# Value products of an attention kernel: one pass over 128 keys against two half passes over 64 keys, and the order of the work between the scores

### What does this kernel compute?

```python
# x: (2, 8192, 1024); 16 heads of 64; page-causal mask with pages of 16 tokens; 8 latent keys that all see
x = x + attn(layernorm(x)); x = x + experts(layernorm(x))

def attn(x):
    q, k, v = rope(x @ Wq), rope(x @ Wk), x @ Wv            # per head
    k_full, v_full = concat(k, lat_k @ W_lk), concat(v, lat_v @ W_lv)
    scores = einsum('bhtd,bhsd->bhts', q, k_full) / 8
    mask: tpos[s] < (t // 16 + 1) * 16, latents always
    return einsum('bhts,bhsd->bhtd', softmax(scores), v_full) @ W_out

def experts(x):
    top-2 of 8 by softmax of x @ Wg; sum of weight * (silu(x @ W1[e]) * (x @ W2[e])) @ W3[e]
```

### What does the change do?

1. Each value product A is cut in two by keys. The stationary operand has 64 partitions instead of 128. In turn 0, head 0 takes keys 0 to 63 on rows 0 to 63 of the array and head 1 keys 64 to 127 on rows 64 to 127; in turn 1 the sides are swapped. Matmuls of the two heads alternate. There are twice as many of them, each of 65 moving columns as before.
2. Accumulators: each head has a bank of its own (before, each bank held two query blocks of both heads); the readers' layouts follow.
3. A wait for the last product is put where the turn changes.
4. The scheduler: A items have a turn; a change between 64-row work (S, A) and 128-row work (fills) is charged 96 ns; a change of turn has to be 330 ns behind the last A; value products have a low rank while a run of fills is under `CONT` ns and fewer than `BACKLOG` wait; work does not begin within `START` ns of the next scores if it needs a change to 128 rows. Halves need no longer go in the order of the units.
5. Waits for a half wait for both of its turns, by counts in the new order.

```diff
--- before.py
+++ after.py
@@ -43,6 +43,10 @@
 NPT = 3
 NVA = 8
 SLACK = 400
+CONT = 1100
+BACKLOG = 6
+START = 200
+HOLD = 15
 
 GROUPS = [range(4, 8), range(8, 12), range(12, 16)]
 PITCH = 4612
@@ -243,7 +247,7 @@
         old = []
         if s >= NKV:
             co, jo = SEGS[s - NKV]
-            old = [(("A", NUMBER["key", co, 8 * jo + 6], 1), 200)]
+            old = [(("A", NUMBER["key", co, 8 * jo + 2 * k], h, turn), 200) for k in range(4) for h in (0, 1) for turn in (0, 1)]
         need = [(("KS", 2 * j + n, p // 2), 5000) for n in range(2)]
         need += [(("VS", 2 * j + n, p // 4), 5000) for n in range(2)]
         put(("SL", s), "SP", 120, *old, *need)
@@ -282,7 +286,7 @@
             put(previous, "PE", n / 2.4 + 5, *cost)
             more = []
             if kind == "key" and KEYN[u] >= NPB:
-                more = [(("A", KEYU[KEYN[u] - NPB], h), 220)]
+                more = [(("A", KEYU[KEYN[u] - NPB], h, turn), 220) for turn in (0, 1)]
             raw = 93 if kind == "key" and (kb + h) // 4 < NRAW else 0
             put(("E", u, h), "ACT", n * 1.667 + 59 + raw, (previous, 213), *more)
             slot[h] = ("E", u, h)
@@ -292,29 +296,27 @@
             final = u == last_unit(c) and FINAL[c]
             for h in (0, 1):
                 after = [(("M", u, h), 200) if kb >= 16 * i else (("E", u, h), 338)]
-                if h == 1:
-                    after.append((("A", u, 0), 0))
-                elif KEYN[u]:
-                    after.append((("A", KEYU[KEYN[u] - 1], 1), 0))
-                if kb == 8 * j0 and c and h == 0:
+                if c:
                     after.append((("AC", c - 1), 150))
                 if final and h == 1:
                     after.append((("E", NUMBER["lat", c - p % 4, 0], 0), 338))
                     after += [(("LVE", 0), 150), (("LVE", 1), 150)]
-                put(("A", u, h), "PE", (2 * (n // 128) + (8 if final and h else 0)) * 29.8, *after)
+                for turn in (0, 1):
+                    put(("A", u, h, turn), "PE", (n // 128 + (4 if final and h else 0)) * 31 + 4, *after)
             if u == last_unit(c):
                 more = []
+                halves = [(x, 230) for x in job if x[0] == "A" and UNITS[x[1]][1] == c]
                 if not FIRST[c]:
                     more.append((("PL", c), land))
                 elif not FINAL[c] and PARTN[c] >= NPT:
                     co = PARTS[PARTN[c] - NPT]
                     more.append((("AD", co), 0) if FINAL[co] else (("PS", co), 5000))
                 if c in PARTN:
-                    put(("AC", c), "DVE", 750, (("A", u, 1), 230), *more)
+                    put(("AC", c), "DVE", 750, *halves, *more)
                 if FINAL[c]:
                     P = FINAL_OF[c]
                     own = ("AD" if c in PARTN else "AC", c)
-                    put(own, "DVE", 1100, *([(("AC", c), 60)] if c in PARTN else [(("A", u, 1), 230)]), *([(("N", P - 2, 0), 200)] if P >= 2 else []))
+                    put(own, "DVE", 1100, *([(("AC", c), 60)] if c in PARTN else halves), *([(("N", P - 2, 0), 200)] if P >= 2 else []))
                     fill("N", (P,), 260, ("NM", P), "DVE", 500, (own, 150))
 
     put(("WO",), "POOL", 900, *[(done("QP", i, 3, 1), 200) for i in range(4)])
@@ -367,12 +369,16 @@
     fills = 0
     going = partner = None
     mode = None
+    side = flip = run = 0
     late = {"ST": 6000}
     number = {x: n for n, x in enumerate(job)}
     for x in job:
         if not left[x]:
             ready[job[x][0]].append(x)
     never = float("inf")
+
+    def rows(x):
+        return 64 if x[0] in ("S", "A") else 128
 
     def push(t):
         nonlocal count
@@ -395,6 +401,11 @@
                         best = (0, nxt)
                     else:
                         room = turn + SLACK - now
+                        waiting = [x for x in ready[e] if x[0] == "A" and at[x] <= now]
+                        backlog = len(waiting)
+                        oldest = max([number[x] for x in waiting], default=0) - 100000
+                        if waiting:
+                            oldest = max(number[x] for x in waiting) - HOLD
                         for x in ready[e]:
                             if x[0] == "S":
                                 continue
@@ -406,10 +417,20 @@
                                         continue
                                 elif going != x[:-1]:
                                     continue
-                            if job[x][1] + (96 if mode == "S" else 0) > room and x[0] not in ("N",):
+                            if x[0] == "A" and x[3] != side and now < flip:
+                                push(flip)
                                 continue
-                            if best is None or rank[x] < best[0]:
-                                best = (rank[x], x)
+                            begin = mode == 64 != rows(x)
+                            if job[x][1] + (96 if mode != rows(x) else 0) > room and x[0] != "N":
+                                continue
+                            if begin and turn < now + START and x[0] != "N":
+                                continue
+                            r = rank[x]
+                            if x[0] == "A":
+                                behind = x[3] != side and number[x] < oldest
+                                r = (5 if mode == 128 and run < CONT and backlog < BACKLOG else 0.5 if behind else 1, r[1])
+                            if best is None or r < best[0]:
+                                best = (r, x)
                 else:
                     for x in ready[e]:
                         if at[x] > now:
@@ -425,9 +446,11 @@
                 begun[x] = now
                 ns = job[x][1]
                 if e == "PE":
-                    now_mode = "S" if x[0] == "S" else "F"
-                    ns += 96 if now_mode != mode else 0
-                    mode = now_mode
+                    ns += 96 if rows(x) != mode else 0
+                    run = ns + (run if rows(x) == mode else 0)
+                    mode = rows(x)
+                    if x[0] == "A":
+                        side, flip = x[3], now + ns + 330
                     if x[0] == "S":
                         ahead += 1
                     name = x[:-1]
@@ -533,6 +556,17 @@
         if x[0] == "S":
             slot_before[x[1:]] = held[x[2]]
             held[x[2]] = ("E", *x[1:])
+
+    begins, ended, nth_half = {}, {}, {}
+    for x in order["PE"]:
+        if x[0] == "A":
+            c = UNITS[x[1]][1]
+            nth_half[x[1:]] = len(nth_half) + 1
+            begins.setdefault(c, x)
+            ended[c] = nth_half[x[1:]]
+
+    def added(u, h):
+        return max(nth_half[u, h, 0], nth_half[u, h, 1])
 
     rates = [x for x in order["ACT"] if x[0] in ("RS", "RSQ")]
     rate_n = {x: n + 1 for n, x in enumerate(rates)}
@@ -744,7 +778,7 @@
                     p = CHAINS[c][1]
                     if s >= NKV:
                         co, jo = SEGS[s - NKV]
-                        sp.wait_ge(S["p_a"], nth["A", NUMBER["key", co, 8 * jo + 6], 1])
+                        sp.wait_ge(S["p_a"], max(added(n, h) for n in (NUMBER["key", co, 8 * jo + 2 * k] for k in range(4)) for h in (0, 1)))
                     for n in (rot_n["K", 2 * j, p // 2], rot_n["K", 2 * j + 1, p // 2]):
                         sp.wait_ge(S[f"st_k{n % 2}"], 32 * (n // 2 + 1))
                     for n in (vst_n[2 * j, p // 4], vst_n[2 * j + 1, p // 4]):
@@ -966,6 +1000,7 @@
 
             pe.wait_ge(S["ld_c"], 48)
             pe.wait_ge(S["g_ms"], 5)
+            halves = []
             for x in order["PE"]:
                 kind = x[0]
                 if kind in FILLS:
@@ -1065,13 +1100,15 @@
                                           qsl[64 * hd:64 * (hd + 1), c % NQS, cols(u)])
                     m.then_inc(S["p_s"], 1)
                 elif kind == "A":
-                    u, h = x[1:]
+                    u, h, turn = x[1:]
                     what, c, kb = UNITS[u]
                     i, p, j0, j1 = CHAINS[c]
                     s, slot = seg_of(u), KEYN[u] % NPB
                     last = FINAL[c] and u == last_unit(c) and h == 1
-                    if kb == 8 * j0 and h == 0 and c:
+                    if x == begins[c] and c:
                         pe.wait_ge(S["d_acc"], nth["AC", c - 1])
+                    if halves and halves[-1][3] != turn:
+                        pe.wait_ge(S["p_a"], len(halves))
                     if last:
                         pe.wait_ge(S["a_exp"], nth["E", NUMBER["lat", c - p % 4, 0], 0])
                         pe.wait_ge(S["d_lv"], 2)
@@ -1079,18 +1116,20 @@
                         pe.wait_ge(S["d_mask"], nth["M", u, h])
                     else:
                         pe.wait_ge(S["a_exp"], nth["E", u, h])
-                    for hd in range(2):
-                        for qb in range(first_col(u) // 128, 4):
```

(34 more changed lines are left out.)

### Where does the old version spend its time?

One profiled execution on the slowest core, in us unless ns is written; L12 is line 12 of the kernel. 1 busy time (PEld: TensorE's weight loads), 2 busy tenths in 40 slices (PEclk: granted clock), 3 DMA queues, 4 the chain that ended last, 5 costly groups with the idle time before them and its releaser, 6 DMA issues. The chain is left out here.

```text
span 2480.8 us, 64825 instructions; the slowest of 8 cores (2434.7 to 2480.8 us)
## 1 busy us (share of the span) xinstructions
PE 2170.5 (87%) x27556; PEld 1379.0 (56%) x27564; DVE 1174.5 (47%) x2086; ACT 1598.3 (64%) x1950; POOL 371.2 (15%) x526
## 2 busy tenths in 40 slices
PE   3589778999999999999999998659899999999970
PEld 1234234444344444444444444349899999999970
DVE  3577556334314444324445443455546445534536
ACT  0036257999898899888888889315455665555540
POOL 2211101110201010101011101042211111111105
PEclk8889889999999999999999999859999999999995
DMA  9965957555437334547344437148788888888889
GB/s 169 187 207 165 219 172 218 154 151 160 137 108 174 104 107 148 176 119 169 113 119 130 159 111 163 52 132 155 150 145 141 150 148 146 139 141 148 135 245 319
DMA packets 162702, 383.75 MB, mean 155 GB/s; under 512 B 33776, under 2 KB 51568, under 8 KB 159728
## 3 DMA queue, kind: packets, MB, share of 16 engines
q0 software_dynamic: 72704, 193.76, 40.6%
q1 hardware_dynamic: 89712, 185.84, 24.4%
HBM read 431.63 MB, written 77.96 MB: 205 GB/s over the span
## 5 line engine op out<-in xcount | busy, mean ns | idle before, releaser
L1266 ACT ACTIVATE prob<-ps 128x1024 bf16<-128x1024 f32 (+3 forms) x1024 | 854.2, 877 | 150.9 <-PE ps L1064 103.5
L1064 PE MATMUL ps<-qsl,kseg 64*128 64x512 bf16 (+3 forms) x2560 | 453.2, 357 | 38.5 <-ACT prob L1266 22.4
L1605 DVE TENSOR_TENSOR hid<-hid,ps 128x1024 bf16<-128x1024 bf16 x256 | 312.7, 1222 | 318.4 <-ACT hid L1288 318.4
L1084 PE MATMUL ps<-vseg,prob 128*128 128x65 bf16 x8704 | 451.3, 195 | 8.4 <-DVE prob L1396 5.8
L1084 PEld LDWEIGHTS ps<-vseg,prob 128*128 128x128 bf16 x8704 | 331.4, 98 | 227.5 <-issue 170.6
L1288 ACT ACTIVATE hid<-ps 128x1024 bf16<-128x1024 f32 x256 | 262.2, 1024 | 270.7 <-PE ps L1188 270.7
L1064 PEld LDWEIGHTS ps<-qsl,kseg 64*128 64x128 bf16 x2560 | 121.3, 93 | 423.5 <-issue 328.0
L1016 PE MATMUL ps<-xb,wk_sb 128*128 128x512 bf16 x1024 | 295.6, 395 | 30.7 <-DVE rot_sb L1379 13.2
L1036 PE MATMUL ps<-wv_sb,xb 128*128 128x512 bf16 x1024 | 292.5, 389 | 19.3 <-DVE rot_sb L1379 13.6
L1182 PE MATMUL ps<-xtm,ring 128*128 128x0 bf16 x4096 | 274.9, 221 | 22.8 <-DVE xtm L1587 12.8
L1266 ACT ACTIVATE prob<-ps,rate 128x1024 bf16<-128x1024 f32 (+1 forms) x256 | 265.2, 1088 | 38.7 <-PE ps L1064 22.3
(11 more groups left out here) (167 smaller groups left out, 1450.4 us busy)
## 6 DMA issues: line engine op xcount, KB each, us to landing
ring<-wuvy POOLq DMA_DIRECT2D x192, 512.0 KB, 6.4
vseg<-v_scr SPq DMA_DIRECT2D x160, 260.0 KB, 4.2
kseg<-k_scr SPq DMA_DIRECT2D x160, 256.0 KB, 3.2
xs<-xr SPq DMA_DIRECT2D x64, 512.0 KB, 5.7
v_scr<-vsb POOLq DMA_DIRECT2D x32, 520.0 KB, 4.1
xb<-xt POOLq DMA_DIRECT2D x16, 1024.0 KB, 15.5
k_scr<-rot_sb POOLq DMA_DIRECT2D x128, 128.0 KB, 5.5
x<-xr SPq DMA_DIRECT2D x16, 512.0 KB, 4.6
```

The costliest lines, as they stand in the source:

```text
L1064: m = pe.matmul(pS[h][:, hd, cols(u)], kseg[64 * hd:64 * (hd + 1), s % NKV, k0:k0 + 128], qsl[64 * hd:64 * (hd + 1), c % NQS, cols(u)])
L1084: m = pe.matmul(pA[:, qb // 2, 130 * (qb % 2) + 65 * hd:130 * (qb % 2) + 65 * (hd + 1)], prob[:, slot, h, hd, 128 * qb:128 * (qb + 1)], vs ...
L1266: a.activation(out, pS[h][:, :, cols(u)], AF.Exp, scale=scale).then_inc(S["a_exp"], 1)
L1605: v.tensor_tensor(part, part, ps[2 * (u % 2) + 1][:, :, :], ALU.mult).then_inc(S["d_h"], 1)
```

### What were the times without the change?

| | |
|---|---|
| time, median of 3 runs | 2,493.26 us (2,486.3 to 2,502.47) |
| the profiled execution | 2,482.61 us; span 2,480.8 us on the slowest core |
| spans of the cores | 2,434.7 to 2,480.8 us |
| TensorE matmul busy | 2,170.5 us (87%), 27,556 instructions |
| TensorE weight load busy | 1,379.0 us (56%), 27,564 instructions |
| ScalarE busy | 1,598.3 us (64%) |
| VectorE busy | 1,174.5 us (47%) |
| GpSimd busy | 371.2 us (15%) |

### Faster or slower?

New time over old: 0.983, so faster.

| | before | after |
|---|---|---|
| time, median | 2,492.53 us (2,486.3 to 2,502.47) | 2,448.69 us (2,445.81 to 2,451.45) |
| ratio of the times | | 0.983 (95%: 0.9802 to 0.9858) |
| spans of the cores, profiled execution | 2,434.7 to 2,480.8 us | 2,384.6 to 2,448.4 us |
| first scores to last value product, mean of 8 cores | 1,400.7 us | 1,361.5 us |
| from there to the end, mean of 8 cores | 912.1 us | 909.2 us |

The kernel is 44 us faster, half of the 88 us that were forecast, and nearly all of that lies in the attention stage (39 us). The last two lines of the table are read from the starts of the matmuls in the traces.

What follows compares the result with a forecast made beforehand. The prediction took the tensor engine as the tightest engine of the attention stage. Its terms, -105 us for passages and +15 us for changes of row half, gave -90 us and 2,405 us, range 2,335 to 2,485.

Steps and rivals of the forecast that it cites:

- Passages between 64-row and 128-row work: Attention stage, tensor engine: each switch between 64-row and 128-row matmuls costs about 0.10 us; fewer switches save 105 us.
- A pair of half products for the price of a whole one: Attention stage, value products: the two row halves overlap, so a pair costs 31 ns and 270 us stays 270.
- The feared outcome: Attention stage: row-half products don't overlap, adding 270 us against about 105 saved, some 2,650 us; slower by over 1%: 0.14.
- What is added: Attention stage: 8,704 more value matmuls without extra time if halves overlap, plus 15 us for drains at changes of row half.
- The scalar engine as the limit: Attention stage, 310 to 1,550 us: the scalar engine's 170 us of idle time is the ceiling of the gain there.
- a theory in which it hid half of the saving: Attention stage, posed after the traces: TensorE saves 75 to 100 us net, half hidden by the scalar engine; no chance given.

### Why was the prediction wrong by half: the saving was sized well, its costs were not?

**Passages between 64-row and 128-row work: right.** The prediction took 0.10 us for one passage and 105 us for those that would go. The kernel's order has 2,432 passages before and 1,468 after, 964 fewer. In the traces the median step from scores to value products fell from 319 ns to 209 (same turn) or 223 (other turn), and the step from a value product to a fill rose from 29 to 123 ns. At 0.10 us each, 964 are 96 us. The Trainium skill (TensorEngine Tiling (Array Packing), Key Properties) says that a change of tiling mode drains TensorE; the trace agrees, with 0.10 us lost at each passage.

**A pair of half products for the price of a whole one: right.** The prediction took 31 ns for both. Outside of gaps over 100 ns, a pair takes 31.5 ns and a whole product took 32.1. The feared outcome, half products that do not overlap, did not occur: the partner starts 4 ns (median) after the first.

**What is added: the step that failed.** The prediction allowed 15 us, for the changes of turn, and nothing else for the half form. It counted TensorE's work but did not ask whether twice as many instructions would arrive in time; where it named instructions, it was only as the pace at which half products could be issued. Two things came to about 56 us:

- Instruction blocks that come late, about 29 us a core (20.8 to 35.1), plus about 3 us ahead of other work. TensorE's instructions come in packets of 256. With 17,408 products and as many weight loads instead of 8,704, the median block lasts 6.4 us instead of 11.2, and a block that the DMA engines bring late leaves TensorE with nothing to do. The gaps stand at the same place of a block of 256, end 1.0 to 1.6 us after a packet has landed, vanish when the products are whole in the same order (gaps of 1.9 us a core are left, none at that place of a block), and shrink to 16.0 us when the DMA engines carry less (busy for 0.37 of the time instead of 0.54).
- Changes of turn, about 24 us. A turn is the pairing of heads with row halves, and at its change TensorE waits for the last product. Of 779 changes, 71 have no other work in between, and the next product starts 254 ns later instead of 26: 71 x 0.228 = 16 us. 578 stand behind scores and cost 14 ns each, 8 us. The prediction's 15 us were near the first of these alone.

**The sum.** -96 for the passages, -5 for the pairs (8,704 x 0.6 ns), +32 for late blocks, +24 for changes of turn is -45 us. The attention stage became 39 us shorter in the mean of eight cores, the kernel 44 us. TensorE's time lost to a lower granted clock (one less the granted share, summed over the stage) was 42 us against 34, which would be 8 us; with lighter exponentials both kernels lost 44, so whether the half form lowers the clock is not settled. The scalar engine's part, below, is not in the sum either.

**The main cause, outright.** The gain is real and comes from fewer passages, and the longer runs of fills carry it: with the half products kept but the fills in short runs as before, 1,850 passages were left and the kernel was 0.8% slower than before (ratio 1.0076, 1.0034 to 1.0118). It is half of the forecast because the half products give back about 56 us of the 96 on TensorE itself: 32 because blocks of instructions come late, 24 by changes of turn. With the new order kept and the products whole, which costs 974 passages and takes away late blocks and turn waits, the kernel took 2,468 to 2,471 us, only some 20 us more than with half products.

**The scalar engine as the limit: a small part.** The prediction took its idle time (170 us) as a ceiling that would not be reached. With the exponentials cut to about half in both kernels, the change was worth 2.4% instead of 1.7%, some 16 us more. So it hides about that much (the two intervals, 1.8 to 3.0% and 1.4 to 2.0%, overlap a little), and a theory in which it hid half of the saving is refuted (80 us or more were expected of it, 59 came).

**The range.** 2,335 to 2,485 us held the time, but the point forecast, 2,405 us, was 44 us too low. The late blocks, which follow from the number of instructions, were nowhere in the sum, although the page before showed the queue that brings them.

**Left open.** The whole products in the new order were also 14 us ahead of the kernel before in the attention stage, with about as many passages (2,442 and 2,432). They lost 27 us to a lower granted clock against 34, so 7 of the 14 may be that; what the order of the value products is worth by itself was not run apart. The half products with short runs of fills were 24 us behind the kernel before in the stage where the prices above give some 7 us ahead; the clock may be 15 of that, the rest is not explained. What the late blocks cost in time of the whole kernel was not isolated: lighter DMA traffic sped up the kernel before by 26 us as well. In the attention stage it took 26 us from the changed kernel and 14 from the kernel before, and the 11 more are near the 12.7 us by which the gaps shrank.

### What carries over to other kernels?

When a change multiplies the instructions of an engine, work out how long 256 of them last and compare it with the time that the DMA engines need to bring a block: here blocks that lasted 11.2 us were never late between products, and at 6.4 us some 20 of 180 made a gap of more than 0.3 us there, 28.7 us in all. A gap "on issue" that repeats at multiples of 256 instructions and ends shortly after a packet of the instruction queue is that. Count the passages between tiling forms in the order itself before pricing them: here the saving followed from that count (964 fewer), and only an order that made runs longer turned the half form into time.

### What did the runs show of the hardware?

- A passage between 64-row and 128-row matmuls costs 94 to 110 ns in either direction (29 to 123 ns, 215 to 312 ns, 209 to 319 ns).
- Two 65-column products on the two row halves of the array start 4 to 6 ns apart, and pairs follow each other every 31.5 ns: four instructions (two weight loads, two matmuls) in that time are no limit as long as the instructions are there.
- A change of row half that has to wait for the products on the other one takes 254 ns from start to start when nothing is put in between, instead of 26; behind the scores it costs 14 ns more than none (223 against 209).
- TensorE's instructions come in packets of 16,384 bytes that take 0.9 to 1.8 us each, a few up to 2.3; when one is late, TensorE goes on 1.0 to 1.6 us after it has landed. How late one comes depends on the other traffic (28.7 us of gaps at a DMA share of 0.54, 16.0 at 0.37).
